# A two-layer recurrent block: loop written out, score masks replaced by a selection on GpSimd, key sums on GpSimd, new orders

## The chip, the cores and the metric

One core of one Trainium2 chip runs the program. The metric is the device time of one execution in microseconds; the time of a version is the median of its runs. Five engines work side by side and meet at semaphores: TensorE (PE), VectorE (DVE), ScalarE (ACT), GpSimd (POOL) and SyncE (SP), which here only issues DMAs.

## The reference

`x` holds 16 batches of 512 positions with 128 features. Two layers follow one another; in each, `x = x + attention(xn) * silu(ffn(xn))` with `xn = layernorm(x)`. The attention of both layers is causal. Cut to what matters:

```
# layer 0: 16 heads of 64, all on one shared key/value vector per position, one "null" key in front
q   = (xn @ Wq) * 64 ** -0.5                       # (b, h, i, d)
kv  = concat([null_kv, xn @ Wkv])                  # keys are the values
sim = where(causal_mask, -max, q @ kv.T)
out = softmax(sim) @ kv @ Wout                     # times silu of a gated feed-forward net
# layer 1: 16 heads of 8
att = where(causal, q @ k.T / sqrt(8), -inf)
out = softmax(att) @ v @ W_proj + b_proj           # times silu of a small per-channel net
```

## The kernel before

The kernel is a list of steps for one batch, and every engine walks the same list and does its own part of each step. The names of the steps are `kind.layer.number...`. A software pipeline runs layer 0 of batch *i* and layer 1 of batch *i* - 1 in the same trip: `FIRST` (L85) is layer 0 of the first batch alone, `BOTH` (L101) a trip with both, `LAST` (L122) layer 1 of the last batch. `BOTH` is run 15 times by a hardware loop on every engine (`Fori(1, B)`, for example L1091). All waits in the loop compare a semaphore with a count that grows with the loop's register.

The order of these lists is written out by hand. Every step that goes through PSUM takes the next of seven banks in turn (`bank_plan`, L135); the eighth, `SUMS`, holds the denominators and the output of layer 0. A step that fills a bank waits until the one before in that bank is drained.

The steps that matter here, with their lines:

- `ln`, `nx`, `xt` (L619 to L646, L838): layer norm. VectorE takes the statistics, GpSimd computes `rstd` by a power (L430), VectorE normalizes (L639), TensorE transposes (L843), ScalarE copies the bank twice (L455, L456) and VectorE keeps the rest of the rounding (L645). Then `kv` (L850) multiplies by the key/value weights.
- `prep0.p` (L857): the queries of heads 2p and 2p + 1 as three products; ScalarE and VectorE evacuate the leading part and the rest, and SP copies parts of them to other partitions with five DMAs (L369 to L382).
- `sm` (L871): scores of a head with queries in rows, for the row maximum on VectorE (L681). `max` and `mt` (L684, L901) split the maxima, transpose them and bring them by DMA into the rows that the next step multiplies.
- `st.layer.head.unit` (L907 for layer 0, L920 for layer 1): the transposed scores, key block in rows. For each head, unit 0 is key block 0 with 512 queries, unit 1 is key block 1 with 384, unit 2 is blocks 2 and 3 with 256 columns each (the last repeats 128 queries). Each unit begins with a mask: a bf16 matmul of `maskk_b` with the identity (`masked`, L824 to L830) that writes -1e30 above the diagonal, and then a `k_lead` and a `k_rest` product add the scores (L916, L917). ScalarE takes the exponential into `probs` (L495). `probs[0]` holds four heads, so that the exponentials of the next four wait until the denominator step has read them (`probs_used`, L491).
- `av0.p.part` (L951): probabilities times values of two heads, in two half steps; the first waits for the exponentials of the pair.
- `den.g` (L966): the denominators of four heads. A product with a one-hot block sums the probabilities over the keys: four key blocks of 512, 384, 256 and 128 columns for each head, in two passes each. `denc` (L523) copies the result; `lt` and `rt` (L980, L987) transpose it and its reciprocal.
- `norm`, `out0` (L994, L1000): normalization and output of layer 0, in the next trip.
- `gate`, `up`, `down`: layer 0's feed-forward net. `s1`, `ex`, `con`, `ffo`: layer 1's. `v1`, `prep1`, `av1`, `tr`, `att`, `proj`: layer 1's attention and its projection; `proj` on VectorE ends in the output (L786 to L795).

GpSimd in a trip does nothing but the two `rstd` steps (L434 to L436).

Of the kernel before, what the change touches and what calls it, by code (L numbers as in the profile page):

```python
# [17 lines left out]

# [27 lines left out]
CHAIN = (10, 15)  # L46
# [33 lines left out]
def steps(text):  # L80
# [5 lines left out]
    ln.0 nx.0 xt.0 kv prep0.0 gate.0 prep0.1 up.0 gate.1 vs up.1 prep0.2 sm.0.0.0 sm.0.0.1 sm.0.1.0 sm.0.0.2 sm.0.1.1  # L86
    prep0.3 sm.0.1.2 sm.0.2.0 sm.0.2.1 sm.0.3.0 sm.0.3.1 sm.0.2.2 sm.0.3.2 max.0.0 gate.2 up.2 sm.0.4.0 mt.0.0
    sm.0.5.0 sm.0.4.1 sm.0.6.0 sm.0.5.1 down sm.0.4.2 sm.0.6.1 sm.0.7.0 st.0.0.0 st.0.1.0 st.0.0.1 st.0.1.1 st.0.0.2
    st.0.1.2 st.0.2.0 prep0.4 sm.0.5.2 st.0.3.0 sm.0.7.1 st.0.2.1 st.0.3.1 sm.0.6.2 st.0.2.2 sm.0.7.2 max.0.1 st.0.3.2
    av0.0.0 mt.0.1 av0.0.1 av0.1.0 den.0 av0.1.1 prep0.5 sm.0.8.0 st.0.4.0 st.0.5.0 st.0.4.1 sm.0.9.0 st.0.5.1  # L90
    sm.0.8.1 st.0.4.2 st.0.5.2 prep0.6 sm.0.9.1 st.0.6.0 sm.0.8.2 st.0.7.0 st.0.6.1 sm.0.9.2 sm.0.10.0 sm.0.11.0
    st.0.7.1 sm.0.10.1 st.0.6.2 sm.0.10.2 sm.0.11.1 st.0.7.2 sm.0.11.2 max.0.2 prep0.7 sm.0.12.0 sm.0.13.0 av0.2.0
    mt.0.2 av0.2.1 av0.3.0 den.1 av0.3.1 sm.0.12.1 st.0.8.0 st.0.9.0 sm.0.14.0 sm.0.12.2 st.0.8.1 st.0.9.1 st.0.8.2
    st.0.9.2 sm.0.13.1 sm.0.14.1 st.0.10.0 sm.0.15.0 st.0.11.0 sm.0.13.2 sm.0.15.1 st.0.10.1 st.0.11.1 sm.0.14.2
    st.0.10.2 sm.0.15.2 st.0.11.2 av0.4.0 max.0.3 mt.0.3 av0.4.1 av0.5.0 den.2 av0.5.1 st.0.12.0 st.0.13.0 st.0.12.1
# [33 lines left out]
""")  # L129


SUMS = 7


def bank_plan(steps):  # L135

    uses, order = [0] * 8, {}
    turn = 0

    def take(name, bank=None):  # L140
        nonlocal turn
        if bank is None:
            bank, turn = turn % 7, turn + 1
# [1038 lines left out]
```

## Time and profile before

| | us |
|---|---|
| median of 3 runs (2440.49 to 2440.77) | 2440.71 |
| the profiled execution | 2446.91 |
| its span, first to last instruction | 2444.5 |
| TensorE busy in it | 2285.3 |
| VectorE busy | 1679.3 |
| ScalarE busy | 1250.6 |
| GpSimd busy | 39.2 |

The profile records one execution. A busy time is the time in which at least one instruction of an engine was running, so overlapping matmuls are counted once; the duration of a single matmul reaches from its first read to a modelled end, and what one really costs the stream is the distance from its start to the start of the next. An idle time is booked on the instruction after it and on what released that instruction. Weight loads (PEld) run beside the matmuls. The granted clock of TensorE is given as a share of full speed: 1.00 is 2.4 GHz and 0.50 is 1.2 GHz. fp32 matmuls appear twice in the counts, one for each of their two passes.

### The profile page before, as it was taken

What the parts mean: (1) busy time and instruction counts of PE and PEld (TensorE: products, weight loads), DVE (VectorE), ACT (ScalarE), POOL (GpSimd) and SP (SyncE); (2) the same over time, 40 slices, a digit from 0 to 9 for tenths busy, and PEclk for the clock granted to TensorE, in tenths of its full rate; (3) what the DMA queues carried; (4) which work ended last, traced back from release to release, by engine and by line L of the source; (5) the groups of instructions that cost most, each with busy time, mean ns of one, the idle gap of its engine ahead of it and who ended that gap; (6) DMA issues with size and microseconds to landing.
All of it is one profiled execution on the core that took longest, in us unless ns stands there. A gap on an engine that the chain in (4) does not pass through costs nothing.

```text
span 2444.5 us, 52456 instructions
## 1 busy us (share of the span) xinstructions
PE 2285.3 (93%) x17200; PEld 1465.9 (60%) x17200; DVE 1679.3 (69%) x6303; ACT 1250.6 (51%) x2561; POOL 39.2 (2%) x44
## 2 busy tenths in 40 slices
PE   3999999999999999999999999999999999999977
PEld 2675665757556565665757556565665757556543
DVE  5578585866858578585876858578585876858554
ACT  1446365463645636365463645636365463655624
POOL 1000000000000000000000000000000000000000
PEclk9999999999999999999999999999999999999987
DMA  4221110212112021110212112021110312112000
GB/s 133 54 55 35 47 45 26 67 24 58 45 34 54 18 68 35 47 45 25 67 24 58 45 32 54 20 68 35 47 45 22 71 24 58 45 30 54 22 10 6
DMA packets 84621, 107.33 MB, mean 44 GB/s; under 512 B 12160, under 2 KB 43008, under 8 KB 84096
## 3 DMA queue, kind: packets, MB, share of 16 engines
q1 hardware_dynamic: 84352, 103.84, 17.4%
q8 instruction: 157, 2.57, 0.5%
q14 instruction: 112, 0.92, 0.1%
HBM read 13.62 MB, written 4.19 MB: 7 GB/s over the span
## 4 chain that ended last, share of the span: by engine, by line
PE 77%; issue 11%; DVE 6%; ACT 3%; SPq 1%; POOL 1%; DMA 0%; DVEq 0%; POOLq 0%; ACTq 0%
PE bank L962 10%; PE bank L916 7%; PE bank L884 6%; PE bank L917 6%; PE bank L1059 5%; PE bank L974 4%; PE bank L1009 4%; PE bank L820 3%; PE bank L826 3%; PE bank L897 3%; PE bank L821 3%; PE bank L822 3%; PE bank L932 3%; PE bank L829 2%; PE bank L948 2%
## 5 line engine op out<-in xcount | busy, mean ns | idle before, releaser
L681 DVE CUSTOM_DVE_ANT_0 bank<-bank,res 128x256 f32<-128x256 f32 (+3 forms) x2048 | 945.2, 523 | 154.0 <-PE bank L897 81.5
L495 ACT ACTIVATE probs<-bank 128x384 f32<-128x384 f32 (+1 forms) x768 | 375.7, 537 | 119.6 <-PE bank L917 110.7
L507 ACT ACTIVATE probs<-bank 128x384 f32<-128x384 f32 (+1 forms) x768 | 341.6, 533 | 130.5 <-PE bank L932 127.0
L916 PE MATMUL bank<-q_two,k_lead 128*128 128x256 f32 (+2 forms) x1024 | 383.2, 385 | 0.0
L962 PE MATMUL bank<-probs,v 128*64 128x512 f32 (+3 forms) x2048 | 328.0, 444 | 4.2 <-PE bank L974 2.9
L917 PE MATMUL bank<-q_max,k_rest 128*128 128x256 f32 (+2 forms) x1024 | 319.7, 323 | 0.0
L681 DVE DVE_READ_ACCUMULATOR2_ANT rowmax<- 128x1 f32 x2048 | 290.2, 142 | 0.3
L884 PE MATMUL bank<-k_lead,q_two 128*128 128x256 f32 (+2 forms) x1024 | 278.1, 351 | 1.2 <-DMA q_max<-q_max 0.8
L443 ACT ACTIVATE o<-bank 128x512 f32<-128x512 f32 x192 | 114.7, 597 | 265.4 <-PE bank L962 190.1
L962 PEld LDWEIGHTS bank<-probs,v 128*64 128x64 f32 x2048 | 128.6, 136 | 181.2 <-issue 164.9
L884 PEld LDWEIGHTS bank<-k_lead,q_two 128*128 128x128 f32 x1024 | 170.6, 189 | 61.7 <-issue 41.9
L916 PEld LDWEIGHTS bank<-q_two,k_lead 128*128 128x128 f32 x1024 | 201.4, 197 | 1.0
L917 PEld LDWEIGHTS bank<-q_max,k_rest 128*128 128x128 f32 x1024 | 196.1, 192 | 0.0
L826 PE MATMUL bank<-ident_b,maskk_b 128*128 128x128 bf16 x1024 | 170.9, 226 | 14.6 <-ACT o L443 7.4
L1059 PE MATMUL bank<-probs,v 128*32 128x512 f32 (+3 forms) x2048 | 163.6, 444 | 2.6 <-ACT probs L507 2.6
L826 PEld LDWEIGHTS bank<-ident_b,maskk_b 128*128 128x128 bf16 x1024 | 79.2, 97 | 134.3 <-issue 93.6
L974 PE MATMUL bank<-probs,res 128*32 128x512 f32 (+3 forms) x2048 | 151.1, 436 | 0.0
L1009 PE MATMUL bank<-wout,o 128*128 128x128 f32 x1024 | 143.1, 276 | 0.0
L1009 PEld LDWEIGHTS bank<-wout,o 128*128 128x128 f32 x1024 | 138.3, 193 | 6.8
L897 PE MATMUL bank<-k_st,q_st 32*128 32x256 f32 (+2 forms) x1024 | 124.1, 398 | 13.1 <-DVE rowmax L681 11.2
L474 ACT ACTIVATE cut<-bank,res 128x512 fp32r<-128x512 f32 x128 | 99.6, 778 | 61.8 <-DVE q_st L671 53.3
L514 ACT ACTIVATE den_s<-bank 128x512 f32<-128x512 f32 x48 | 28.7, 598 | 182.9 <-PE bank L822 182.8
(144 smaller groups left out, 3056.3 us busy)
## 6 DMA issues: line engine op xcount, KB each, us to landing
q_two<-q_max SPq DMA_DIRECT2D x256, 128.0 KB, 2.3
q_two<-q_rest SPq DMA_DIRECT2D x256, 128.0 KB, 2.3
q_max<-q_max SPq DMA_DIRECT2D x128, 128.0 KB, 2.3
x_t<-x_dram SPq DMA_DIRECT2D x33, 256.0 KB, 3.8
q_max<-max_t SPq DMA_DIRECT2D x256, 4.0 KB
q_st<-max_t SPq DMA_DIRECT2D x256, 4.0 KB
out<-x_t SPq DMA_DIRECT2D x16, 256.0 KB, 2.3
probs<-stg_dram SPq DMA_DIRECT2D x1, 2048.0 KB, 9.8
```

The source lines that it names most:

```text
L495: nc.scalar.activation(probs[0][:, h % GH, a:b], ps[:, 0:b - a], ACT.Exp, scale=float(D0) ** -0.5).then_inc(drained(stp), 1)
L507: nc.scalar.activation(probs[1][:, j, a:b], ps[:, 0:b - a], ACT.Exp, scale=float(D1) ** -0.5).then_inc(drained(name), 1)
L681: last = v.tensor_tensor_reduce(ps[:, at:at + w], ps[:, at:at + w], R("maskq")[:, T - w:T], 1.0, -3e38, ALU.add, ALU.max, rowmax[layer][:, ...
L826: mm(ps[:, 0:P], maskk_b[:], ident_b[:], start=True, stop=False, skip_group_check=True)
L884: last = mm(ps[:, at:at + w], q_two[:, h % RING, P * qb:P * qb + P], k_lead[:, 0:w], start=True, stop=True)
L897: last = mm(bank(name)[:, at:at + w], q1_st[rows, g % 2, P * qb:P * qb + P], k1_st[rows, g % 2, 0:w], start=True, stop=True)
L916: mm(ps[:, o], k_lead[:, ks], queries(q_two[:, h % RING], qs), start=False, stop=False, skip_group_check=True)
L917: last = mm(ps[:, o], k_rest[:, h % 2, ks], queries(q_max[:, h % RING], qs), start=False, stop=True, skip_group_check=True)
L962: last = mm(ps[D0 * c:D0 * c + D0, P * kb:T], v0[:, kb, :], pr, start=kb == 0, stop=kb == 2, skip_group_check=True)
L974: last = mm(ps[32 * j:32 * j + 32, P * kb:T], R("onehot")[:, 32 * g:32 * g + 32], pr, start=kb == 0 and g == 0, stop=kb == NB - 1 and g == ...
L1009: last = mm(ps[:, c], o0[:, p, c], wout[:, p, :], start=p == 0 and n == 0, stop=False, skip_group_check=True)
L1059: last = mm(ps[32 * j:32 * j + 32, P * kb:T], v1[:, kb, at:at + 32], pr, start=kb == 0, stop=kb == 2, skip_group_check=True)
```

## The change

The loop is gone: `flow_order()` writes the steps of all trips out in one list of pairs (step, batch), each engine walks that list in Python, and every wait has a constant. A new class `Flow` in place of `Trip` deals the banks over the whole list. GpSimd now walks the list too. For layer 0, the transposed scores have no mask; after the exponentials, GpSimd sets the probabilities above the diagonal to zero by a selection, for two heads at once, and then adds the key blocks 1, 2 and 3 of two heads into `key_sum`. The denominator product reads the first 128 columns of the probabilities (key block 0, first 128 queries) and the 384 columns of `key_sum`. The lists `FIRST` and `BOTH` have new orders; `LAST` is as it was. Layer 1 keeps its masks, and the row maxima of both layers keep theirs.

```
+LATE = {stp for stp in LAST}
+def flow_order():
+    order = [(stp, 0) for stp in FIRST]
+    for i in range(1, B):
+        order += [(stp, i - (stp in LATE)) for stp in BOTH]
+    return order + [(stp, B - 1) for stp in LAST]
...
+        key_sum = sb("key_sum", [P, 2 * GH, 384])
...
 GpSimd
-            rstd_of(0, 0)
-            with pool.Fori(1, B) as i:
-                for layer in order:
-                    rstd_of(i, layer)
-            rstd_of(B, 1)
+            def diagonals(pr, u):
+                first = pr[:, :, 0:1024].rearrange("p h (n c) -> p h n c", n=2)[:, :, :, 0:P]
+                second = pr[:, :, 768:1280].rearrange("p h (n c) -> p h n c", n=2)[:, :, :, P:2 * P]
+                return first if u == 1 else second
+            def causal(pr):
+                for j in range(2):
+                    last = nc.gpsimd.affine_select(pr[:, j], pr[:, j], [[0, 2], [1, P]], ALU.is_ge, 0.0, base=0, channel_multiplier=-1)
+                return last
+            def add_keys(i, h):
+                pr, total = probs[0][:, (h - 1) % GH:h % GH + 1, :], key_sum[:, (h - 1) % (2 * GH):h % (2 * GH) + 1, :]
+                if h % GH == 1 and (i >= 1 or h >= 2 * GH):
+                    pool.wait_ge(probs_used, count(i, probs_used, h // GH - 1))
+                pool.wait_ge(selected, count(i, selected, h + 1))
+                for n, (kb, wide) in enumerate(((1, 384), (2, 256), (3, 128))):
+                    at = KOFF[kb]
+                    if n >= 1:
+                        pool.wait_ge(keys_added, count(i, keys_added, 3 * (h // 2) + n))
+                    nc.gpsimd.tensor_tensor(total[:, :, 384 - wide:384], (pr[:, :, P:T] if n == 0 else total[:, :, 384 - wide:384]),
+                                            pr[:, :, at:at + wide], ALU.add).then_inc(keys_added, 1)
+            for stp, i in flow.order:
+                bank, filled, drained = flow.at(i)
+                kind = stp[0]
+                if kind == "ln":
+                    rstd_of(i, stp[1])
+                elif kind == "st" and stp[1] == 0 and stp[2] % 2 == 1 and stp[3] >= 1:
+                    h, u = stp[2:]
+                    pool.wait_ge(drained(stp), after(i, stp))
+                    causal(diagonals(probs[0][:, (h - 1) % GH:h % GH + 1, :], u)).then_inc(selected, 1)
+                    if u == 2:
+                        add_keys(i, h)
...
 ScalarE, denc
+                    act.wait_ge(drained("down"), after(i, "down"))
...
 TensorE, st of layer 0
-                        masked(ps, u)
                         for kb in ((0,), (1,), (2, 3))[u]:
                             ks, qs, o = SPANS[kb]
-                            mm(ps[:, o], k_lead[:, ks], queries(q_two[:, h % RING], qs), start=False, stop=False, skip_group_check=True)
-                            last = mm(ps[:, o], k_rest[:, h % 2, ks], queries(q_max[:, h % RING], qs), start=False, stop=True,
-                                      skip_group_check=True)
+                        mm(ps[:, o], k_lead[:, ks], queries(q_two[:, h % RING], qs), start=True, stop=False)
+                        last = mm(ps[:, o], k_rest[:, h % 2, ks], queries(q_max[:, h % RING], qs), start=False, stop=True)
...
 TensorE, av0, first half
-                            for name in trip.distinct(("av0", p), ("st", 0, 2 * p + 1, 2), *early):
+                        pe.wait_ge(selected, count(i, selected, 2 * p + 2))
+                        for name in flow.distinct(i, ("av0", p), *early):
...
 TensorE, den
-                        for kb in range(NB):
+                    pe.wait_ge(keys_added, count(i, keys_added, 3 * GH // 2 * (g + 1)))
+                    for c, src in ((slice(0, P), probs[0][:, :, 0:P]), (slice(P, T), key_sum[:, GH * (g % 2):GH * (g % 2) + GH, :])):
                             for j in range(GH):
-                                pr = probs[0][:, j, KOFF[kb]:KOFF[kb] + kw(kb)]
-                                last = mm(ps[32 * j:32 * j + 32, P * kb:T], R("onehot")[:, 32 * g:32 * g + 32], pr,
-                                          start=kb == 0 and g == 0, stop=kb == NB - 1 and g == NG - 1, skip_group_check=True)
+                            last = mm(ps[32 * j:32 * j + 32, c], R("onehot")[:, 32 * g:32 * g + 32], src[:, j, :], start=g == 0 and c.start == 0,
+                                      stop=g == NG - 1 and c.stop == T, skip_group_check=True)
```

The order of the trip with both layers, before and after:

```
-    ln.0 nx.0 xt.0 lt kv gate.0 prep0.0 rt vs up.0 norm.0 prep0.1 norm.1 gate.1 norm.2 prep0.2 out0.0 norm.3 sm.0.0.0
...
-    sm.0.15.2 av1.2.0 av0.5.1 max.0.3 mt.0.3 av1.2.1 st.1.3.0 den.2 st.1.3.1 ffo st.0.12.0 st.1.3.2 st.0.13.0
-    st.0.12.1 st.0.13.1 st.0.12.2 st.0.13.2 st.0.14.0 av1.3.0 av1.3.1 st.0.15.0 tr.0 tr.1 st.0.14.1 tr.2 tr.3 av0.6.0
-    att st.0.15.1 st.0.14.2 proj st.0.15.2 av0.6.1 av0.7.0 den.3 av0.7.1 denc
+    ln.0 nx.0 xt.0 lt kv prep0.0 rt vs norm.0 norm.1 norm.2 prep0.1 norm.3 norm.4 out0.0 gate.0 prep0.2 out0.1
+    sm.0.0.0 sm.0.1.0 norm.5 out0.2 up.0 sm.0.0.1 norm.6 sm.0.1.1 sm.0.0.2 out0.3 sm.0.1.2 out0.4 sm.0.2.0 norm.7
+    sm.0.2.1 gate.1 out0.5 sm.0.3.0 sm.0.2.2 up.1 sm.0.3.1 sm.0.3.2 out0.6 gate.2 max.0.0 up.2 out0.7 mt.0.0 sm.0.4.0
+    ln.1 prep0.3 sm.0.4.1 down st.0.0.0 st.0.1.0 nx.1 sm.0.5.0 sm.0.4.2 st.0.0.1 st.0.1.1 sm.0.5.1 sm.0.5.2 xt.1
+    st.0.0.2 st.0.1.2 sm.0.6.0 sm.0.7.0 prep0.4 prep1.0 st.0.2.0 st.0.3.0 sm.0.6.1 s1 st.0.2.1 st.0.3.1 sm.0.7.1
+    av0.0.0 sm.1.0.0 ex.0 av0.0.1 v1 ex.1 ex.2 sm.1.0.1 ex.3 st.0.2.2 st.0.3.2 prep0.5 con.0 sm.1.0.2 av0.1.0 sm.0.6.2
+    sm.0.7.2 max.1.0 av0.1.1 max.0.1 sm.0.8.0 mt.1.0 ex.4 sm.0.8.1 ex.5 mt.0.1 sm.0.8.2 sm.0.9.0 ex.6 ex.7 sm.0.9.1
+    sm.0.10.0 prep1.1 st.1.0.0 sm.0.11.0 den.0 st.1.0.1 sm.0.10.1 st.0.4.0 sm.0.9.2 sm.0.10.2 st.0.5.0 sm.0.11.1
...
+    st.0.10.2 sm.0.13.2 sm.0.14.0 max.1.3 st.0.11.2 st.1.2.2 mt.1.3 sm.0.15.0 sm.0.14.1 sm.0.15.1 sm.0.14.2 sm.0.15.2
+    av1.2.0 max.0.3 av0.5.0 av1.2.1 mt.0.3 av0.5.1 st.1.3.0 den.2 st.1.3.1 st.1.3.2 st.0.12.0 st.0.13.0 st.0.12.1
+    st.0.13.1 st.0.12.2 av1.3.0 st.0.13.2 av1.3.1 st.0.14.0 tr.0 tr.1 tr.2 tr.3 st.0.15.0 st.0.14.1 st.0.15.1
+    st.0.14.2 att st.0.15.2 proj av0.6.0 av0.6.1 av0.7.0 av0.7.1 den.3 denc
```

## Rows read from the trace of the kernel before

**Rows 1.** The page, busy time, share of the span and instructions of each engine.

```profile
PE 2285.3 (93%) x17200; PEld 1465.9 (60%) x17200; DVE 1679.3 (69%) x6303; ACT 1250.6 (51%) x2561; POOL 39.2 (2%) x44
```

**Rows 2.** Waits of TensorE: in total us, times, the longest.

```profile
PE bank L843 <- DVE xn L639: 57.8, 15, 18.5
PE bank L850 <- DVE x_rest L645: 26.0, 16, 3.3
```

**Rows 3.** Timeline of TensorE, score units of layer 0: start us, duration us.

```profile
309.39 0.23 PE L826 MATMUL bank<-ident_b,maskk_b 128*128 128x128 bf16 x1
...
309.74 0.40 PE L917 MATMUL bank<-q_max,k_rest 128*128 128x512 f32 x1
309.98 0.23 PE L826 MATMUL bank<-ident_b,maskk_b 128*128 128x128 bf16 x1
...
310.57 0.23 PE L826 MATMUL bank<-ident_b,maskk_b 128*128 128x128 bf16 x1
...
310.87 0.33 PE L917 MATMUL bank<-q_max,k_rest 128*128 128x384 f32 x1
311.05 0.23 PE L826 MATMUL bank<-ident_b,maskk_b 128*128 128x128 bf16 x1
...
311.81 0.28 PE L829 MATMUL bank<-ident_b,maskk_b 128*128 128x256 bf16 x1
...
312.29 0.28 PE L917 MATMUL bank<-q_max,k_rest 128*128 128x256 f32 x1
312.41 0.28 PE L829 MATMUL bank<-ident_b,maskk_b 128*128 128x256 bf16 x1
```

**Rows 4.** Timeline of all engines from one trip's end to the next one's head.

```profile
268.21 1.05 PE L1087 MATMUL bank<-res,den_s 128*128 128x128 f32 x8
...
270.95 0.69 DVE L794 TENSOR_TENSOR x_t<-x_t,f 128x512 f32<-128x512 f32 x1
...
273.98 0.87 DVE L624 BATCH_NORM_STATS2 stats<-x_t 128x6 f32<-128x128 f32 x4 [2.35 <-issue]
...
274.62 1.30 PE L962 MATMUL bank<-probs,v 128*64 128x384 f32 x8 [0.18 <-PE bank L974]
...
275.66 1.01 POOL L430 TENSOR_TENSOR rstd<-var_e,half_neg 128x4 f32<-128x4 f32 x1 [108.28 <-DVE var_e L632]
...
276.70 1.11 DVE L639 TENSOR_SCALAR xn<-x_t,mv,rstd 128x128 f32<-128x128 f32 x4 [1.12 <-POOL rstd L430]
...
278.67 0.65 PE L843 MATMUL bank<-res,xn 128*128 128x128 f32 x4 [2.75 <-DVE xn L639]
...
281.30 2.07 PE L850 MATMUL bank<-xf,res 128*128 128x512 f32 x2 [1.54 <-DVE x_rest L645]
```

**Rows 5.** Busy times in short stretches after that head; PEclk is the column after POOL.

```profile
284.00:286.00 2.00, 2.00 (x7) 1.49 (x6) 1.92 (x3) 0.63 (x3) 0.00 (x0) 0.50 0.00 0
286.00:288.00 2.00, 2.00 (x15) 1.91 (x14) 1.13 (x3) 1.65 (x3) 0.00 (x0) 0.84 0.06 15
```

**Rows 6.** Groups of instructions by line: busy us, mean ns of one.

```profile
L974 PE MATMUL bank<-probs,res 128*32 128x512 f32 (+3 forms) x2048 | 151.1, 436 | 0.0
```

**Rows 7.** Timeline of the weight loads in one denominator step.

```profile
272.53 0.13 PEld L974 LDWEIGHTS bank<-probs,res 128*32 128x32 f32 x4 [0.30 <-issue]
272.96 0.13 PEld L974 LDWEIGHTS bank<-probs,res 128*32 128x32 f32 x4 [0.30 <-issue]
273.28 0.13 PEld L974 LDWEIGHTS bank<-probs,res 128*32 128x32 f32 x4 [0.19 <-issue]
```

**Rows 8.** The page, DMA issues: count, KB each, us to landing.

```profile
q_two<-q_max SPq DMA_DIRECT2D x256, 128.0 KB, 2.3
```

**Rows 9.** Groups of instructions by line, GpSimd.

```profile
L430 POOL TENSOR_TENSOR rstd<-var_e,half_neg 128x4 f32<-128x4 f32 x32 | 32.2, 1007 | 2312.5 <-DVE var_e L632 2312.5
L416 POOL MEMSET q_max<- 128x4096 f32 x1 | 3.5, 3516 | 0.0
```

**Rows 10.** Groups by line and shape, ScalarE: exponentials of 384 columns.

```profile
L495 ACT ACTIVATE probs<-bank 128x384 f32<-128x384 f32 x512 | 237.1, 501 | 94.1 <-PE bank L917 88.5
```

More of the change, by code:

```diff
@@ L45 @@
 EPS = 1e-5
-CHAIN = (10, 15)
 RING = 8
@@ L85 @@
 FIRST = steps("""
[L86 to L95, printed above, removed]
@@ L132 @@
 SUMS = 7
[L135 to L143, printed above, removed]
-        order[name] = (bank, uses[bank])
-        uses[bank] += 1
-    for st in steps:
-        kind = st[0]
-        if kind in ("st", "sm") and st[1] == 1:
-            for j in range(GH):
-                take(st + (j,))
-        elif kind in ("st", "sm"):
-            take(st)
-        elif kind == "prep1":
-            take(("prep1", "q", st[1]))
-            take(("prep1", "k", st[1]))
-        elif kind in ("den", "out0"):
-            if st[1] == 0:
-                take((kind,), SUMS)
-        elif kind in ("av0", "av1"):
-            if st[2] == 0:
-                take(st[:2])
-        elif kind not in ("ln", "nx", "max", "denc"):
-            take(st)
-    return order, uses
@@ L297, in two_layers, with counting @@
         counts = {}
[L299 removed]
+        def counting(name, per, step=1, base=0):
             s = sem(name)
[L302 removed]
+            counts[s.name] = per, step, base
             return s
         def count(i, s, n):
[L307 to L308 removed]
+            per, step, base = counts[s.name]
+            return (i * per + n + base) * step
@@ L333, in two_layers @@
+        selected = counting("selected", H)
+        rt_made = counting("rt_made", 1)
+        th_made = counting("th0_made", NHID + 1), counting("th1_made", 1)
+        dve_chain = sem("dve_chain0"), sem("dve_chain1")
         passed = sem("passed")
         loads, setup_v, setup_p, setup_g, setup_b = sem("loads"), sem("setup_v"), sem("setup_p"), sem("setup_g"), sem("setup_b")
-        full = bank_plan(BOTH)[1]
-        trips = [Trip(s, full, banks, bank_filled, bank_drained) for s in (FIRST, BOTH, LAST)]
@@ L338, in two_layers @@
-        for trip in trips:
-            trip.missing = [n - k for n, k in zip(full, trips[0].uses)]
+        flow = Flow(flow_order(), banks, bank_filled, bank_drained)
+        nth, after = flow.nth, flow.after
         block = ctx.enter_context(nc.Block())
@@ L1090, in _ @@
-            trip_pe(0, trips[0])
-            with pe.Fori(1, B) as i:
-                trip_pe(i, trips[1])
-            trip_pe(B, trips[2])
+                            if m == 0:
+                                pe.wait_ge(drained(name), nth(i, name))
+                            rows = slice(32 * j, 32 * j + 32)
+                            last = mm(bank(name)[:, at:at + w], q1_st[rows, g % 2, P * qb:P * qb + P], k1_st[rows, g % 2, 0:w],
+                                      start=True, stop=True)
```

1314 lines of the change are left out of this document (649 added, 665 removed).

## The prediction

> **What bounds the kernel now.** I read the page's busy shares first, then what TensorE waited for, then its timeline. TensorE is busy for 2285.3 of the 2444.5 us span (93%), VectorE 69%, ScalarE 51%, GpSimd 2% [rows 1]. So a microsecond taken off TensorE's stream is a microsecond off the time, while its suppliers stay ahead of it. The few waits sit in one place: of 159 us idle, 57.8 and 26.0 us are the transposition of the normalized input (L843) and the product after it (L850) [rows 2], the head of every trip. Less the longest of each, which are the program's start (18.5 and 3.3 us), that leaves 62 us, some 4 for each of the 15 trips of the loop. Inside a trip TensorE hardly waits. Two things are to be seen in its timeline: what a mask costs [rows 3], and what a trip's head costs [rows 4, 5].
>
> The profiled execution took 2446.9 us, 2.4 more than its span and 6.2 more than the median of the runs (2440.7). I make the sum against it and take the 6.2 off at the end.
>
> **Masks removed.** A score unit is a mask matmul and two or four matmuls behind it. First unit of a head: mask at 309.39, next mask at 309.98, so 0.59 us; its last 512-column matmul takes 0.24 (309.74 to 309.98) and without the mask there are two such, 0.48. Gain 0.11. Second unit: 310.57 to 311.05 is 0.48, two of 0.18 make 0.36. Gain 0.12. Third: 311.81 to 312.41 is 0.60, four of 0.12 make 0.48. Gain 0.12 [rows 3]. Layer 0 has 16 heads x 3 units x 16 batches = 768: 256 x 0.11 + 512 x 0.12 = 90 us. Layer 1 keeps its masks.
>
> **Key sums.** The denominator step takes 151.1 us for 64 steps [rows 6], 2.36 each, for 512 + 384 + 256 + 128 = 1280 columns in two passes, four heads side by side. A 512-column pass takes 0.43 us (272.53 to 272.96), a 384-column one 0.32 (272.96 to 273.28) [rows 7]. After the change there are 128 + 384 columns: 2 x (0.43 / 4 + 0.32) = 0.86, with 0.16 around it 1.02. That saves 1.3 us a step, 83 us.
>
> **The loop written out.** At a trip's end VectorE ends the output at 271.64 and starts the next layer norm at 273.98, having waited for nothing the profile shows; the normalized input is ready at 277.81 and TensorE starts on it only at 278.67 [rows 4]. From the end of the projection's matmuls (269.26) that is 9.4 us, 2.35 + 0.8 of them the loop's. Written out, 6.3 us remain. The new order puts four half steps of 1.2 us and the short denominator behind the projection, 5.9 us of cover. So the 2.75 us wait shrinks to 0.4; I take 0.7. The next wait (1.54 us, for a copy on ScalarE and a subtraction on VectorE) has no more cover in the new order: it stays.
> The clock pays as well. After this pause TensorE is granted 0.50, the 1.2 GHz level, and gets 2.4 GHz back at about 286.6 [rows 5]; from 281.30 that is 5.3 us at half speed, 2.65 lost, 40 us in 15 trips. A shorter pause should slow it for less time; no row shows by how much. Bounds are nothing and all 40 us; I take a third, 13. With 15 x 2.05 = 31 less in the wait that makes 44; 40 after rounding down for the trip whose wait I can't see. The new orders by themselves I cost at nothing: every engine keeps its steps, and the last batch's layer 1 is as before. What moves with DMAs are the query preparations, five on SP's queue each, landing 2.3 us after issue [rows 8]. The nearest reader is sm.0.6.0 behind prep0.3, with down, six score units and the transposition xt.1 between, some 7 us; the two rounds of DMAs and the two evacuations before them take about 6. Without that cover the difference would be TensorE's wait, once a batch.
>
> **GpSimd's new work.** For two heads it runs four selections of 256 elements and three additions of 768, 512 and 256, all on 128 partitions. No row has either. From below, all run as its memset does: 3516 ns for 4096 elements, 0.86 ns each, with nothing to start [rows 9]: 0.9 + 1.3 = 2.2 us. From above, each carries the whole 1.01 us of the rstd step, and additions go at three times the memset's time per element: 7.1 + 0.9 + 3.8 = 12 us. I take 5, near the memset, the one streaming row, with 0.2 to start each and additions at half its rate: a selected unit (two selections) 0.8, the additions 3.2. Eight pairs and two rstd steps make 42 us a batch, of 140 (2247 / 16), so GpSimd is not the bound at either end.
> The GPSIMD Engine Reference of the Trainium skill (3.1, Elementwise) gives 4497 ns for an addition of 2048 elements. By it the three additions would be 3.4 us, an estimate, and the sum the same.
>
> Who waits for it: probability products (each pair), denominators, and through those the exponentials of the next four heads; behind its additions queues the rstd of the next trip. The tightest place is av0.1.0: between the second pair's last scores and it stand prep0.5, con.0 and sm.1.0.2, 3 x 0.24 + 2 x 0.43 + some 0.4 = 2.0 us, against an exponential of 0.50 [rows 10] on a ScalarE that then has extra copies before it, and 0.8 of selection. I put 1 us a trip there, 16 us in all; at the low bound nothing, at the high one, with 2.4 us a selected unit, 3.5 a trip. At the trip's end the last pair's sums are ready 0.75 + 0.8 + 3.2 = 4.8 us after its scores; projection and four half steps give 5.8. The rstd needs VectorE's variance, now there at 275.6 [rows 4], without the loop 4.0 us after the projection and 4.9 after the scores, so it isn't held up. At 5 us a pair both fit by under a microsecond.
>
> **Sum.** 90 + 83 + 40 - 16 = 197 us off 2446.9: 2249.9, or 2244 for the runs. TensorE would be busy for some 2285 - 173 - 13 = 2100 us of 2247; VectorE's same 1679 us become 75%.
>
> **Rivals.** *The head of the trip costs nothing any more* (B): the clock stays up, no new wait. Another 27 + 16 us, and 10 more from the wait: 2191. For it: the chain is 6.3 us against 5.9 of cover. Against: 1.54 us of waiting remain.
> *New waits inside the trip* (C): VectorE has 105 us (1679 / 16) in 140 instead of 153 us a batch, and seven banks are turned over faster; ScalarE's three exponentials of a head (1.6 us) now outlast its scores (1.3). If the head's gain is lost too (40 us) and every trip gets 2 us of waits more, 2244 + 72 = 2316.
> A mechanism that would bring C about is a shared port: VectorE's operations with two inputs in SBUF (0.69 us for the one at 270.95 [rows 4]; some 23 in a trip by the code) would stand behind a GpSimd addition of 1 to 2 us, a third of the time, half its length: 23 x 0.33 x 0.8 = 6 us a trip on VectorE, mostly in its slack, 1 to 2 on TensorE. Of C's chance 0.20 below, 0.10 is this one's.
> The SBUF page of the Trainium skill (SBUF — State Buffer, Who interferes with whom) has this rule: a VectorE instruction with two SBUF inputs and a GpSimd one that reads SBUF exclude each other. GpSimd reads nothing but rstd's input here, so the trace of before can't bear on it.
> *The mask's 0.12 us is not the mask's* (the change doesn't give what it removes): part may be the next weights' load, which would stay. Half of 90 us lost: 2289, inside C's span.
> *GpSimd late* (slower): if a pair costs 15 us, over 2 us an instruction, with units of 3.5 and additions of 8, the last two pairs need 3 x 3.5 + 2 x 8 = 26.5 us from the exponential of st.0.13.2, where the order gives TensorE some 11 before the last denominator (a half step of layer 1 1.2, two heads' scores 2.6, 20 transpositions at 0.11, the projection 0.9, four half steps 4.9, less 0.75). It waits some 15 there and 3 at av0.1.0, 18 us x 16 = 288 on 2228: 2516. It turns slower than now at about 12 us a pair (10 + 3.5 us, 216 on 2228 = 2444). Against it: the top of my bounds is just there, and needs the rstd's power as the price of every instruction.
>
> **How the numbers follow.** Forecast (2205 to 2280) 0.50; B (2175 to 2205) 0.18; C with the mask's rival (2280 to 2330) 0.20; GpSimd partly late (2330 to 2436) 0.05; within 0.2% 0.02; slower 0.05. About 0.2%, 5 us, is what a measurement here can tell from no change. Range 2180 to 2320: it leaves out some 2 in 10, parts of B and C and the late cases. Faster 0.93, same 0.02, slower 0.05.
>
> **What would show it.** Right: scores without masks spaced 0.48, 0.36, 0.48; denominator steps near 1 us; the wait at L843's place under 1 us in a trip; GpSimd busy 600 to 700 us; TensorE still over 92%. Wrong: TensorE waiting for GpSimd in the products or denominators over 3 us a trip; a pair over 8 us; waits for VectorE's or ScalarE's releases of banks, over 40 us in all; a head as slow as before.

## The result and the profile after

The changed kernel takes 2344.45 us (median of 4 runs, 2343.84 to 2346.30), the kernel before it 2440.74 on the same chip: a ratio of 0.9606, 95% interval 0.9589 to 0.9622. That is 96 us faster, where 197 were forecast, and above the range of 2180 to 2320.

The page's busy line first (the answer to [rows 1]), then the longest waits of TensorE in the changed kernel (in total us, times, the longest; the answer to [rows 2]).

```profile
PE 2149.2 (92%) x15408; PEld 1421.2 (61%) x15408; DVE 1719.6 (73%) x6303; ACT 1237.7 (53%) x2561; POOL 744.7 (32%) x940
```

```profile
PE bank L842 <- DVE xn L645: 54.6, 18, 18.5
PE bank L849 <- DVE x_rest L651: 21.0, 16, 3.3
PE bank L896 <- DVE rowmax L687: 13.1, 40, 0.5
...
PE bank L905 <- DVE max_parts L705: 7.5, 20, 2.3
...
PE bank L972 <- POOL key_sum L435: 6.3, 16, 1.4
...
PE bank L818 <- DVE rowmax L687: 5.8, 15, 0.4
```

The wait of the layer-1 scores for row maxima stood in the kernel before already (its list of waits):

```profile
PE bank L897 <- DVE rowmax L681: 11.2, 41, 0.5
```

TensorE is busy for 136 us less, instead of the 186 expected, and the wait for the normalized input is as long as before (57.8 then). TensorE's idle time (span less busy time) rises from 159.2 to 193.7 us. Small waits inside the trip that were no part of the forecast have come in: a second one for row maxima (5.8), 5 us more for the maxima's parts (2.5 before), 6.3 for GpSimd's sums. VectorE is busy for 40 us more, though it was given nothing new to do.

A trip's head in the changed kernel, all engines, in order of time (start, duration, what it waited for), to be laid beside [rows 4]:

```profile
401.77 1.16 PE L1085 MATMUL bank<-res,den_s 128*128 128x128 f32 x8 [0.21 <-ACT den_s L454]
...
402.86 4.53 PE L960 MATMUL bank<-probs,v 128*64 128x512 f32 x32
...
403.02 1.81 POOL L435 TENSOR_TENSOR key_sum<-probs 128x768 f32<-128x768 f32 x1
...
403.88 1.50 DVE L798 SCALAR_TENSOR_TENSOR f<-f,den_s 128x512 f32<-128x512 f32 x1
...
404.91 2.75 POOL L435 TENSOR_TENSOR key_sum<-key_sum,probs 128x512 f32<-128x512 f32 x2
...
405.42 1.66 DVE L800 TENSOR_TENSOR x_t<-x_t,f 128x512 f32<-128x512 f32 x1
...
407.71 0.43 PE L972 MATMUL bank<-probs,res 128*32 128x128 f32 x8 [0.32 <-POOL key_sum L435]
...
408.67 1.02 POOL L411 TENSOR_TENSOR rstd<-var_e,half_neg 128x4 f32<-128x4 f32 x1 [1.01 <-DVE var_e L638]
...
409.72 1.12 DVE L645 TENSOR_SCALAR xn<-x_t,mv,rstd 128x128 f32<-128x128 f32 x4 [1.13 <-POOL rstd L411]
...
410.89 1.12 PE L842 MATMUL bank<-res,xn 128*128 128x128 f32 x4 [2.11 <-DVE xn L645]
...
413.90 1.22 PE L849 MATMUL bank<-xf,res 128*128 128x512 f32 x1 [1.04 <-DVE x_rest L651]
```

The loop's 2.35 us are gone, but VectorE's last two steps before the layer norm take 1.50 and 1.66 us, where the kernel before took 0.69 [rows 4]. Both lie beside GpSimd's additions (403.02 to 407.66). From the end of the projection's matmuls (402.93) to the transposition it is 7.96 us now, where the prediction had 6.3; TensorE is through with its work at 408.78, 5.85 us after that end (0.32 of it a wait for GpSimd's sums), where the prediction had 5.9. TensorE waits 2.11 us. Behind that pause the granted clock (the column after POOL) is again 0.50, the 1.2 GHz level, as in [rows 5]; these are windows behind the head of the trip before this one:

```profile
274.00:276.00 2.00, 1.96 (x3) 0.93 (x4) 1.75 (x9) 0.00 (x0) 0.00 (x0) 0.50 0.09 23
276.00:278.00 2.00, 2.00 (x11) 1.60 (x10) 1.21 (x2) 1.17 (x3) 0.00 (x0) 0.66 0.00 0
```

GpSimd's groups, by form (busy us, mean ns of one):

```profile
L422 POOL TENSOR_SCALAR_AFFINE_SELECT probs<-probs 128x256 f32<-128x256 f32 x512 | 196.1, 409 | 935.1 <-ACT probs L505 935.1
```

```profile
L435 POOL TENSOR_TENSOR key_sum<-probs 128x768 f32<-128x768 f32 x128 | 241.3, 1885 | 14.7
L435 POOL TENSOR_TENSOR key_sum<-key_sum,probs 128x512 f32<-128x512 f32 x128 | 169.1, 1321 | 10.0
L435 POOL TENSOR_TENSOR key_sum<-key_sum,probs 128x256 f32<-128x256 f32 x128 | 99.1, 774 | 10.0
```

A pair of heads is 4 x 0.41 + 1.89 + 1.32 + 0.77 = 5.6 us. GpSimd is priced rightly; what it does to VectorE is not.

### The profile page after: what moved, and what is told of

It reads as the page before. It is cut to its first block, busy times and chain, and to the rows that moved or that the text cites. A ratio compares the mean times of both kernels' runs of the same rounds, so it can differ in the third digit from the quotient of the medians.

```text
span 2342.9 us, 45716 instructions
## 1 busy us (share of the span) xinstructions
PE 2149.2 (92%) x15408; PEld 1421.2 (61%) x15408; DVE 1719.6 (73%) x6303; ACT 1237.7 (53%) x2561; POOL 744.7 (32%) x940
## 4 chain that ended last, share of the span: by engine, by line
PE 61%; DVE 17%; ACT 8%; issue 7%; SPq 3%; DMA 3%; POOL 1%; DVEq 0%; POOLq 0%; ACTq 0%
PE bank L1057 7%; PE bank L960 6%; PE bank L914 6%; PE bank L883 6%; DVE bank L687 6%; PE bank L915 5%; PE bank L1007 5%; PE bank L896 3%; PE bank L818 3%; PE bank L820 3%; PE bank L819 3%; DVE rowmax L687 2%; PE bank L929 2%; ACT probs L517 2%; PE bank L849 1%
## 5 line engine op out<-in xcount | busy, mean ns | idle before, releaser
L687 DVE CUSTOM_DVE_ANT_0 bank<-bank,res 128x128 f32<-128x128 f32 (+3 forms) x2048 | 944.2, 520 | 125.4 <-PE bank L883 80.2
L422 POOL TENSOR_SCALAR_AFFINE_SELECT probs<-probs 128x256 f32<-128x256 f32 x512 | 196.1, 409 | 935.1 <-ACT probs L505 935.1
L505 ACT ACTIVATE probs<-bank 128x384 f32<-128x384 f32 (+1 forms) x768 | 363.4, 546 | 66.9 <-PE bank L915 62.3
L517 ACT ACTIVATE probs<-bank 128x384 f32<-128x384 f32 (+1 forms) x768 | 335.7, 546 | 52.0 <-PE bank L929 48.7
L914 PE MATMUL bank<-q_two,k_lead 128*128 128x256 f32 (+2 forms) x1024 | 342.5, 350 | 8.0 <-DMA q_max<-max_t 6.5
L960 PE MATMUL bank<-probs,v 128*64 128x512 f32 (+3 forms) x2048 | 318.9, 443 | 0.0
L435 POOL TENSOR_TENSOR key_sum<-key_sum,probs 128x512 f32<-128x512 f32 (+1 forms) x256 | 268.2, 1048 | 20.1
L435 POOL TENSOR_TENSOR key_sum<-probs 128x768 f32<-128x768 f32 x128 | 241.3, 1885 | 14.7
L914 PEld LDWEIGHTS bank<-q_two,k_lead 128*128 128x128 f32 x1024 | 192.4, 188 | 61.7 <-issue 27.5
L411 POOL TENSOR_TENSOR rstd<-var_e,half_neg 128x4 f32<-128x4 f32 x32 | 32.4, 1013 | 535.0 <-DVE var_e L638 535.0
L784 DVE RECIPROCAL rec<-bank 128x16 f32<-128x16 f32 x64 | 15.9, 248 | 192.6 <-PE bank L1069 192.6
L896 PE MATMUL bank<-k_st,q_st 32*128 32x256 f32 (+2 forms) x1024 | 127.0, 399 | 15.1 <-DVE rowmax L687 13.1
```

The lines of the kernel that those rows point to most:

```text
L422: last = nc.gpsimd.affine_select(pr[:, j], pr[:, j], [[0, 2], [1, P]], ALU.is_ge, 0.0, base=0, channel_multiplier=-1)
L435: nc.gpsimd.tensor_tensor(total[:, :, 384 - wide:384], (pr[:, :, P:T] if n == 0 else total[:, :, 384 - wide:384]), pr[:, :, at:at + wide], ...
L505: nc.scalar.activation(probs[0][:, h % GH, a:b], ps[:, 0:b - a], ACT.Exp, scale=float(D0) ** -0.5).then_inc(drained(stp), 1)
L517: nc.scalar.activation(probs[1][:, j, a:b], ps[:, 0:b - a], ACT.Exp, scale=float(D1) ** -0.5).then_inc(drained(name), 1)
L687: last = v.tensor_tensor_reduce(ps[:, at:at + w], ps[:, at:at + w], R("maskq")[:, T - w:T], 1.0, -3e38, ALU.add, ALU.max, rowmax[layer][:, ...
L896: last = mm(bank(name)[:, at:at + w], q1_st[rows, g % 2, P * qb:P * qb + P], k1_st[rows, g % 2, 0:w], start=True, stop=True)
```

## The experiments

Fourteen runs, each timed beside the kernel before; on their chips that one took 2444.5 to 2446.0 us. Intervals are about 4 us either way. The changed kernel, run again there (e9), took 2343.43.

> The changed kernel once more, so that the three kernels beside it are compared with it on one chip. It took 2344.45 us; the kernel before it took some 5 us more on the chip of the first four experiments than on the first, so 2344 to 2350 is expected here, whichever theory holds.

### The change taken in single steps

**Loop alone** (e1): the kernel before with the loop written out, the banks dealt over the whole list as in the change, and nothing else. From the changed kernel's side: the old orders, the masks in both layers, the denominator over four key blocks, no selection and no addition on GpSimd.

> The loop written out and nothing else: old orders, masks and the full denominator product, GpSimd with its rstd alone. If my price of the loop holds (2.35 us on VectorE and 0.8 us on TensorE at each trip's head), the 2.7 us wait of TensorE before L843's transposition falls below 0.5 and the time by 15 x 2.2 to 2.7, 33 to 40 us, to about 2400 to 2407. If the clock recovers with the shorter pause, up to 40 us more, 2365. Rival: the pause is set by the chain on VectorE, GpSimd and ScalarE and writing out buys under 10 us: 2431 or more.

Measured 2391.95 us, ratio 0.9775 [0.9759, 0.9792]: 54 us less, between what the wait alone and the wait with all of the lost clock would give; the mean granted clock of the profiled execution rises from 0.968 to 0.980. The wait for the normalized input is gone from the trips altogether (23.9 us in two times: the program's start and its last batch):

```profile
PE bank L836 <- DVE xn L639: 23.9, 2, 18.5
```

**Loop and new orders** (e14): the same, with the change's own orders.

> The kernel with the loop written out (first experiment, 2392 us), in the change's own orders, and still nothing else of the change: masks in both layers, denominators over four key blocks, no work on GpSimd but the layer norm's. It closes a row of single steps: loop, order, masks, key sums. Theory: the small waits of 2 us a trip that stay without the additions (small terms under VectorE's, ScalarE's and the DMAs' names) belong to the new orders, so that the orders alone cost 5 to 30 us: 2395 to 2420, and the masks from here to the kernel without additions (2343) are worth 52 to 77. Rival: the orders gain for themselves as the longer cover at the head suggests, and the waits come with the selections and the faster stream: 2370 to 2390.

Measured 2395.96, ratio 0.9795 [0.9779, 0.9811]: 4 us more, at the low end of the theory's range and within the intervals. The new orders give and take: waits for the DMAs that carry the row maxima come in, 9.0 and 6.4 us in 16 times each, where the loop alone had 3.6 us in 2 times.

```profile
PE bank L818 <- DMA q_st<-max_t: 9.0, 16, 2.4
...
PE bank L818 <- DMA q_max<-max_t: 6.4, 16, 1.3
```

**Loop, orders and selections; no key sums** (e6):

```
-                    if u == 2:
-                        add_keys(i, h)
...
-                    pe.wait_ge(keys_added, count(i, keys_added, 3 * GH // 2 * (g + 1)))
-                    for c, src in ((slice(0, P), probs[0][:, :, 0:P]), ...
+                    for kb in range(NB):
                         for j in range(GH):
+                            pr = probs[0][:, j, KOFF[kb]:KOFF[kb] + kw(kb)]
```

> The changed kernel without GpSimd's additions: the denominator products take the four key blocks again, 1280 columns in place of 512. The selections stay. Theory (GpSimd's additions hold back VectorE's operations on SBUF): the denominator costs 5.0 us a trip more, 81 us, but VectorE's last two steps ahead of the layer norm go back from 1.50 and 1.66 us to 0.69, with the wait of 2.1 us and the clock behind it some 3 us a trip (45), and the small waits inside a trip lose 1 to 2.8 us each trip (16 to 45): 2335 to 2365. Rival: the small waits and the longer steps come from the new orders alone: the head and the waits stay, and the time is 2344 + 81 = 2425.

Measured 2343.31, ratio 0.9587 [0.9571, 0.9603]: the same as the whole change. The four key blocks cost TensorE what was expected, and all of it comes back. The page's busy line of e6 (span 2338.9 us) and its wait for the normalized input:

```profile
PE 2184.9 (93%) x16432; PEld 1432.0 (61%) x16432; DVE 1654.6 (71%) x6303; ACT 1240.0 (53%) x2561; POOL 235.6 (10%) x556
```

```profile
PE bank L840 <- DVE xn L643: 24.1, 3, 18.5
```

So TensorE idles for 154.0 us in e6 and 193.7 in the change; 30 of the 40 us between them are the wait for the normalized input (24.1 and 54.6). Its mean granted clock is 0.984 in e6 and 0.968 in the change, which over 2340 us is worth some 37 us (an estimate from these two numbers). Together that is 77 of the 83 us that the sums save TensorE.

VectorE's two last steps and its operations on the row maxima fall to 692, 692, 174 and 170 ns (groups by line; in the changed kernel 1451, 1593, 328 and 318):

```profile
L701 DVE CAST max_parts<-rowmax 128x16 fp32r<-128x16 f32 x128 | 21.7, 170 | 0.1
...
L796 DVE SCALAR_TENSOR_TENSOR f<-f,den_s 128x512 f32<-128x512 f32 x16 | 11.1, 692 | 0.6
```

At the head TensorE goes from the long denominator to the next trip after 0.33 us, and the granted clock stays at 1.00 there, as in 12 of the 15 trips (it falls behind the other three heads; in the change it falls behind all 15):

```profile
269.29 2.36 PE L970 MATMUL bank<-probs,res 128*32 128x512 f32 x32
271.99 0.63 PE L840 MATMUL bank<-res,xn 128*128 128x128 f32 x4 [0.33 <-PE bank L970]
```

```profile
274.00:276.00 2.00, 1.48 (x5) 0.86 (x5) 1.86 (x9) 0.32 (x1) 0.00 (x0) 1.00 0.09 25
```

So the change is a chain of four steps, each measured against the one before:

| step added | time, us | worth | forecast |
|---|---|---|---|
| kernel before | 2444.5 to 2446.0 | | |
| loop written out (e1) | 2391.95 | -54 | -40 |
| own orders (e14) | 2395.96 | +4 | 0 |
| masks out, selections in (e6) | 2343.31 | -53 | -90 + 16 |
| key sums (e9, the change) | 2343.43 | 0 | -83 |

**The change in the old orders** (e2):

> The changed kernel with the two old orders. Theory: GpSimd's chain of selection 0.8 us and additions 4.0 us stands behind each pair, and the old order puts the denominators one or two steps behind the last scores of their four heads, so that each of the 64 waits 1 to 3 us more: 64 x 2 = 128 us on 2344, about 2410 to 2530. Rival: the orders don't matter, since TensorE in the changed kernel waits only 0.3 us a trip for GpSimd: 2335 to 2360.

Measured 2418.43, ratio 0.9888 [0.9872, 0.9905]: 74 us more than the change, inside the expected range. With GpSimd's work in it, the old order makes TensorE wait for GpSimd's sums and selections:

```profile
PE bank L972 <- POOL key_sum L435: 48.9, 18, 2.7
PE bank L960 <- POOL probs L422: 27.6, 32, 1.2
```

The orders are worth nothing by themselves (e14) and 74 us under GpSimd's work: they are its cover.

### What the key sums give back at the head

**VectorE's last two steps in PSUM** (e3): the projection's result is multiplied and added where it stands, in its PSUM bank, so that neither step reads two tensors from SBUF.

```
-                    v.scalar_tensor_tensor(f1[:], f1[:], 0.5, att_t[:], ALU.mult, ALU.mult)...
+                    v.scalar_tensor_tensor(bank(stp)[:], f1[:], 0.5, bank(stp)[:], ALU.mult, ALU.mult)...
-                    v.tensor_tensor(x1_t..., x1_t..., f1[:], ALU.add)...
+                    v.tensor_tensor(x1_t..., bank(stp)[:], x1_t..., ALU.add)...
```

> The output's last three steps on VectorE leave their intermediate in the PSUM bank, so that each has one input in SBUF. Theory (shared port): the two steps that took 1.50 and 1.66 us beside GpSimd's additions fall back to 0.69 each, the head of every trip comes 1.8 us earlier, TensorE's 2.1 us wait before the transposition falls to about 0.4: 15 x 1.7 = 26 us, 2318. Rival (the wait is set by GpSimd, whose rstd stands behind its additions, or by the rest of the chain): the two steps may be shorter, but the time moves by less than 8 us, 2336 to 2345.

Measured 2299.15 (2297.55 to 2302.96), ratio 0.9397 [0.9382, 0.9413]: 45 us less than the change, and faster than both kernels. The two steps take 0.70 and 0.69 us beside the same additions, the pair of additions 2.08 instead of 2.75, and the wait is 0.99 us:

```profile
265.07 0.70 DVE L798 SCALAR_TENSOR_TENSOR bank<-f,bank 128x512 f32<-128x512 f32 x1
...
265.81 0.69 DVE L800 TENSOR_TENSOR x_t<-bank,x_t 128x512 f32<-128x512 f32 x1
...
266.10 2.08 POOL L435 TENSOR_TENSOR key_sum<-key_sum,probs 128x512 f32<-128x512 f32 x2
...
270.56 0.66 PE L844 MATMUL bank<-res,xn 128*128 128x128 f32 x4 [0.99 <-DVE xn L645]
```

The gain passed the expected size because the clock came with it: it falls behind 3 of the 15 heads instead of all. From one L851 to the next, trips of 136.6 to 137.0 us are the rule; the three with the low clock take 138.9, 137.9 and 138.2. In the change every full trip takes 139.8 to 140.2.

**No addition at a trip's end** (e10): the last of the four groups of heads keeps its denominator over four key blocks.

```
-                    if u == 2:
+                    if u == 2 and h < GH * (NG - 1):
                         add_keys(i, h)
...
```

> The changed kernel, with the last of the four groups of heads taken out of GpSimd's additions: its denominator is the product over all four key blocks again, 1.26 us of TensorE more a trip (5.04 / 4), and no addition runs at the end of a trip. Theory: the additions at that place cost more than they save, because they hold VectorE's last two steps (1.50 and 1.66 us) and the shorter product uncovers the chain behind them; the wait of 2.1 us goes under 0.5, the time at 1.2 GHz behind it shortens (2 us a trip), so 15 x (1.6 + 2 - 1.26) = 35 us less than 2344: 2295 to 2325. Rival: only the work added counts: 2344 + 16 x 1.26 = 2364.

Measured 2313.05, ratio 0.9458 [0.9442, 0.9474]: 30 us less, inside the theory's range. Taking work off GpSimd and giving TensorE 1.26 us more a trip makes the kernel faster; the wait for the normalized input is down to 24.1 us in 3 times, 18.5 of them the program's start:

```profile
PE bank L842 <- DVE xn L645: 24.1, 3, 18.5
```

**The same, with the PSUM form** (e11):

> The same, and VectorE's last two steps also work in PSUM, as in the third experiment. Theory (it was the additions that held them): with no addition there, nothing is left to gain, and the time is that of the kernel without the PSUM form within 8 us. Rival: the SBUF form is slow for itself or beside the selections: a further 20 to 45 us less.

Measured 2309.46 [0.9433, 0.9465]: 4 us less, no difference to speak of. Without an addition beside them the two steps take 693 and 692 ns in the SBUF form (e10) and 696 and 691 in the PSUM form (e11), so it was the additions that held them.

**The pause filled** (e5): products that nobody reads, on tiles already loaded, ahead of the two waits at the head.

```
+                    if stp[1] == 0 and i >= 1:
+                        for n in range(8):
+                            mm(ps[:], wq_lead[:, 0], sel[:, 0:4, :].rearrange("p h n -> p (h n)"), start=True, stop=True)
                     pe.wait_ge(xn_made[stp[1]], count(i, xn_made[stp[1]], 1))
...
+                    if i >= 1:
+                        for n in range(4):
+                            mm(ps[:], wq_lead[:, 0], sel[:, 0:4, :].rearrange("p h n -> p (h n)"), start=True, stop=True)
```

> The changed kernel, with TensorE kept busy in the pause at the head of each trip: eight 512-column products that nobody reads before its wait for the normalized input and four before the next wait (some 2.5 us at 2.4 GHz, in pauses of 2.1 and 1.0 us). Theory: the pause is what lowers the granted clock to 1.2 GHz for some 6.5 us behind it, half of which is lost, 3.2 us a trip; kept at 2.4 GHz the kernel gains 15 x 3.2 = 48 us less what the products overrun the pauses (up to 1 us a trip): 2300 to 2325. Rival: the clock falls for another reason, or the extra work delays what follows: 2344 to 2360, and windows behind the head still at 0.50.

Measured 2320.64, ratio 0.949 [0.9474, 0.9505]: 23 us less, at the theory's edge. The windows behind the head are at 1.00, the 2.4 GHz level:

```profile
276.00:278.00 2.00, 1.90 (x10) 1.09 (x9) 1.90 (x6) 1.18 (x2) 0.00 (x0) 1.00 0.08 23
```

With the pauses filled the clock falls behind none of the 15 heads. So the pause is what lowers the clock here, and the lowered clock costs the change some 23 us or more.

**Both together, two ways** (e12: e11 with six such products ahead of the second wait; e13: e3 with four and five):

> The same as the second, and six 512-column products that nobody reads ahead of the wait for the copy of the transposed input (some 1.3 us in a wait of 1.46). Theory: the time at 1.2 GHz hangs on this pause too, and with it filled the clock stays at 2.4 GHz through the head: 15 x 1.5 to 2 us less than the second kernel, 22 to 30 us; windows behind the head at 1.00. Rival: no effect or a loss of up to 10 us.

> The changed kernel with the PSUM form of VectorE's last two steps (the third experiment, 2299 us) and the two pauses of the head filled with four and five 512-column products that nobody reads. Theory: the low clock behind the head (some 4 us a trip in that experiment's windows, half of it lost) goes: 15 x 2 = 30 us less, 2265 to 2280. Rival: the clock was not what was left, 2295 to 2305.

Measured 2307.22 and 2298.65, against 2309.46 and 2299.15 without the products: nothing, the rival both times. My expectations took one trip of e3, with its low clock, for all of them; in that kernel the clock falls in few trips, so little was left to regain.

**The projection earlier** (e15): e3 with the projection's chain two score units earlier in the order; layer 1's half steps `av1.3` move with it.

```
-    st.0.13.1 st.0.12.2 av1.3.0 st.0.13.2 av1.3.1 st.0.14.0 tr.0 tr.1 tr.2 tr.3 st.0.15.0 st.0.14.1 st.0.15.1
-    st.0.14.2 att st.0.15.2 proj av0.6.0 av0.6.1 av0.7.0 av0.7.1 den.3 denc
+    av1.3.0 st.0.13.1 av1.3.1 st.0.12.2 st.0.13.2 tr.0 tr.1 tr.2 tr.3 st.0.14.0 st.0.15.0 st.0.14.1 att
+    st.0.15.1 proj st.0.14.2 st.0.15.2 av0.6.0 av0.6.1 av0.7.0 av0.7.1 den.3 denc
```

> The third experiment's kernel (PSUM form of VectorE's last two steps, 2299 us) with the output projection's chain two score units earlier in the loop's order, so that some 0.7 us more of TensorE's work stands behind the projection. Theory: what is left of the head is cover that is too short (wait of 0.99 us there, 0.5 at the low clock); each 0.1 us of work moved takes 0.1 us off the wait: 2283 to 2295. Rival: the projection's own chain (transpositions, attention output, projection) then waits for its inputs, the pause only moves: 2295 to 2310.

Measured 2344.23, ratio 0.9592 [0.9576, 0.9608]: 45 us more than e3, worse than either theory. GpSimd's chain from the last scores is now the later one: the denominator waits for the sums (16.6 us in all, 1.4 in e3), and the layer norm's rstd stands in GpSimd's queue behind the additions, starting as they end (GpSimd's timeline):

```profile
PE bank L974 <- POOL key_sum L435: 16.6, 16, 1.4
```

```profile
266.08 2.06 POOL L435 TENSOR_TENSOR key_sum<-key_sum,probs 128x512 f32<-128x512 f32 x2
268.10 1.02 POOL L411 TENSOR_TENSOR rstd<-var_e,half_neg 128x4 f32<-128x4 f32 x1
```

These waits are a part of the 45 us: TensorE idles for 206.6 us instead of 178.6, and the clock falls behind 14 of the 15 heads instead of 3 (mean 0.975 instead of 0.984). Two chains meet at the head, VectorE's from the projection and GpSimd's from the last scores, and e3's order has them nearly level.

### What a mask is worth

**Masks back in layer 0** (e4): in the changed kernel, with the selections kept.

> The changed kernel with the 768 mask matmuls put back before layer 0's scores; the selection stays, so nothing else moves. Theory: part of what a mask took was the cost of going over to a new unit, which the first score matmul pays now; in the trace the 48 units of a trip give back 4.0 us, so the masks cost 16 x 4.0 = 64 us, about 2400 to 2412. Rival, the prediction's price: 0.117 us x 768 = 90 us, 2434.

Measured 2408.82, ratio 0.9846 [0.983, 0.9863]: 64 us more than the change, 0.083 us a unit, not 0.117. Units of both kernels in TensorE's timeline, first the change:

```profile
259.24 0.34 PE L914 MATMUL bank<-q_two,k_lead 128*128 128x384 f32 x1
...
259.61 0.34 PE L914 MATMUL bank<-q_two,k_lead 128*128 128x384 f32 x1
...
260.98 0.37 PE L914 MATMUL bank<-q_two,k_lead 128*128 128x256 f32 x1
261.18 0.28 PE L915 MATMUL bank<-q_max,k_rest 128*128 128x256 f32 x1
```

and with the masks back:

```profile
267.02 0.23 PE L824 MATMUL bank<-ident_b,maskk_b 128*128 128x128 bf16 x1
...
267.50 0.23 PE L824 MATMUL bank<-ident_b,maskk_b 128*128 128x128 bf16 x1
...
269.01 0.27 PE L827 MATMUL bank<-ident_b,maskk_b 128*128 128x256 bf16 x1
269.04 0.36 PE L915 MATMUL bank<-q_two,k_lead 128*128 128x256 f32 x1
269.24 0.28 PE L916 MATMUL bank<-q_max,k_rest 128*128 128x256 f32 x1
```

Between score units a 384-column unit goes from 0.48 (267.02 to 267.50) to 0.37 us: the 0.11 that was forecast. Behind the transpositions its first product takes 0.20 us in both (260.98 to 261.18, 269.04 to 269.24), where a repeated one takes 0.12: only the mask's own 0.03 us is saved. Counted over the changed kernel's trace, 406 of the 768 units follow another score unit, and their first product takes 6 ns more than its repeat; 362 follow other work, and take 70 ns more on average, 216 of them over 60. So 768 x 0.117 - 362 x 0.070 = 65 us.

**A narrow product first** (e8): 32 columns ahead of each score unit, overwritten by it.

```
+                    mm(ps[:, 0:32], k_lead[:, SPANS[u][0]], q_two[:, h % RING, 0:32], start=True, stop=True)
```

> The changed kernel with a 32-column product of the same operands ahead of every layer-0 score unit, overwritten by the unit's own first product (768 more matmuls). Theory: the 80 to 105 ns that the first score product takes beyond its own time is the price of coming after another kind of matmul, whichever matmul comes first: the narrow one takes it over, the products behind it fall to 231, 176 and 118 ns, and the narrow one adds 15 to 40 ns a unit, 12 to 30 us in all: 2356 to 2374. Rival: an extra matmul ahead of a unit costs the 0.12 us that the mask matmul did by the prediction, and nothing is taken off the others: 90 us, about 2434.

Measured 2412.06, ratio 0.9867 [0.985, 0.9884]: 69 us more, 0.089 a unit, between the two theories. TensorE's timeline, a unit behind scores and then one behind transpositions:

```profile
269.13 0.42 PE L915 MATMUL bank<-q_two,k_lead 128*128 128x384 f32 x1
269.39 0.34 PE L916 MATMUL bank<-q_max,k_rest 128*128 128x384 f32 x1
...
270.50 0.26 PE L912 MATMUL bank<-q_two,k_lead 128*128 128x32 f32 x1
270.61 0.36 PE L915 MATMUL bank<-q_two,k_lead 128*128 128x256 f32 x1
270.82 0.28 PE L916 MATMUL bank<-q_max,k_rest 128*128 128x256 f32 x1
```

The first product costs 0.26 (269.13 to 269.39) and 0.21 us, not 0.18 and 0.12, after any short matmul, mask or narrow; and behind the transpositions the narrow one pays too (0.11 against 0.03). So most of a mask's price was the 0.08 us that the product behind it lost, and that is lost behind other kinds of work as well. The cause may be a weight load that a short matmul doesn't cover (one of L914's takes 0.19 us in the change's trace); no run here changed a load by itself, so that is not shown.

## Why the prediction was wrong, point by point

**Loop: right in kind, under-sized.** 54 us instead of 40 (e1). The wait went as argued, in the old order even wholly: TensorE's idle time falls by 32 us, from 159.2 to 127.2 (2266.2 busy in a span of 2393.4), where 31 were forecast. Its busy time falls by 19 us with the same 17200 matmuls, where the clock was put at 13. In the change the wait stayed, for the reason given under the key sums.

**Masks: over-sized.** The mis-sized step is "256 x 0.11 + 512 x 0.12 = 90". The 0.11 and 0.12 were read from three units in a row, and hold between score units; the step applied them to all 768. The prediction had this as the rival *the mask's 0.12 us is not the mask's*, with half of it lost; a little under a third was (e4: 64). In the chain of steps the masks give 53: TensorE idles for 141.5 us in e14 (2254.5 busy in 2396.0) and 154.0 in e6. Whether the shorter scores or the selections bring these small waits is not separated.

**Key sums: the term that failed.** "That saves 1.3 us a step, 83 us": TensorE's part is right (by the starts of its matmuls 9.24 us a trip with four key blocks in e6 and 4.08 with sums; 5.16 x 16 = 83). Its price elsewhere was left out of the sum, and is as large. Two sentences failed. "The 2.75 us wait shrinks to 0.4; I take 0.7" reckoned VectorE's chain at 6.3 us, with 0.69 for each of its last two steps. The additions that feed the denominator run just then, the steps take 1.50 and 1.66, the chain takes 7.96, and the wait is 2.1. And the clock's "third" was not regained in the change, for the pause stayed and the mean granted clock is 0.968 as before. The prediction knew the mechanism (the shared port, rival C) and spread it evenly, "a third of the time, half its length", 1 to 2 us a trip on TensorE with a chance of 0.10. It had not looked where in the trip the additions lie: beside the one chain that TensorE waits for.

The SBUF page of the Trainium skill (SBUF — State Buffer, Summary: rules for kernel authors) says that, of a VectorE instruction with two SBUF inputs and a GpSimd one that reads SBUF, the second to issue is blocked until the first finishes. The trace comes near it: VectorE's step starts at 403.88, and the addition beside it runs to 404.83, 0.95 us longer; with its own 0.69 behind that the step would take 1.64, and it took 1.50. The two additions behind it take 0.67 us more than in e3, about one such step. The same page (Who interferes with whom) lists casts among what can contend; the cast of the maxima goes from 170 to 318 ns.

**Small waits in the trip: under-sized.** The 16 us were put at av0.1.0, where none stands. What came, from the kernel before to the change, are waits for maxima (from 11.2 to 13.1 and a new one of 5.8) and their parts (from 2.5 to 7.5), for key sums (6.3) and for the DMAs of the row maxima (from 4.9 to 14.1), which the new orders bring (e14: some 12 us more than with the loop alone) and which the prediction did not look at; it costed the query preparations' DMAs, and those stay near nothing.

**GpSimd's price: right.** 5 us a pair forecast, 5.6 measured; busy 745 against "600 to 700". Its sums come 0.32 us late at the trip's end: "both fit by under a microsecond" was near enough, and e15 shows what happens on the other side of it.

Put together: 14 us more from the loop, 4 less from the orders, 21 less from masks and stalls (74 against 53), 83 less from the key sums: 94 of the 101 us between 197 and 96. The other 7 lie in the intervals and in the kernel before, which took 2446.0 us beside e1 and 2440.7 beside the change.

The prediction's rival C tells the same loss in other terms: the head's gain lost (40 us) and 2 us of new waits a trip (TensorE's idle time is up by 34.5 us, 2.2 a trip) make 2316, and with 26 us less for the masks 2342. The prediction named both but put them into one span up to 2330 instead of adding them. That 2344 lies in the range of *GpSimd partly late* is no support for that rival: TensorE waits 6.3 us in all for GpSimd's sums, and its list of waits has none for the selections.

The best kernel of the study is the change with VectorE's last two steps in PSUM, 2299 us. It gets 44 of the key sums' 83 us (2343 to 2299). TensorE still idles for 178.6 us in it, 25 more than in e6, at the same mean clock of 0.984; the other 14 us stay open.

## What to carry to other kernels

Work moved to an idle engine is paid for by whoever shares its ports, and that price hangs on the place: look up what lies beside it on the chain that the bounding engine waits for, and give that chain its operands in PSUM. When a cover is shortened in the same change (here a denominator of 2.4 us to 1.1), count it against the wait that it covered. A price read from neighbours of the same kind (a score unit behind a score unit) holds only for such neighbours: count how many there are before multiplying.

## What was not expected of the hardware

- One of GpSimd's additions beside VectorE's steps slows both: VectorE's 0.69 us become 1.50 and 1.66, GpSimd's 2.08 become 2.75; an operation on 16 elements goes from 174 to 328 ns.
- A selection on 256 elements takes 409 ns, an addition of 768, 512 and 256 elements 1885, 1321 and 774 ns.
- The clock is uneven behind short pauses. Behind heads with waits of 0.99 and 1.46 us (as read in one trip) it falls to 0.50 in 3 of e3's 15 trips, behind 0.33 and 1.32 in 3 of e6's, behind 2.11 and 1.04 in all 15 of the change's, and with the pauses filled (e5) in none.
